# Where the running sums are cleared and the first sixteen records are loaded

## The diff under test

Both record buffers, their semaphores and the function that loads a batch's sixteen records now belong to the scope around the stages. POOL clears `acc` at the end of its program in the item list stage. SP loads the first batch's records in that stage, as soon as DVE has written `start_i`, and waits for the broadcast of `base` after that. DVE's clear of `acc` and SP's first load are gone from the edge loop's programs.

```diff
--- before.py
+++ after.py
@@ -188,6 +188,15 @@
             return at
 
         edges_ctx = ctx.enter_context(ExitStack())
+        rec = [sb(edges_ctx, f"rec{w}", [P, BT, RC]) for w in range(2)]
+        rec_in = [sem(f"rec_in{w}") for w in range(2)]
+
+        def load_records(sp, batch, w, of=range(NI)):
+
+            for u in of:
+                k0 = sp.value_load(start_i[0:1, ds(batch * NI + u, 1)], min_val=0, max_val=EDGES)
+                sp.dma_start(rec[w][:, u * G:(u + 1) * G, :].rearrange("p j c -> p (j c)"),
+                             rec_d[ds(k0, ITEM), :].rearrange("(p j) c -> p (j c)", j=G)).then_inc(rec_in[w], 16)
         er = sb(edges_ctx, "er", [P, BLOCKS + 1, HT])
         bm = sb(edges_ctx, "bm", [P, 8, HT])
         base = sb(edges_ctx, "base", [P, ITEMS], BF16)
@@ -202,7 +211,7 @@
         junk = sb(start_ctx, "junk", [P, COLS])
         thr = sb(start_ctx, "thr", [P, BLOCKS])
         cnt = sb(start_ctx, "cnt", [P, BLOCKS + 1])
-        cnt_ok, signs_ok = sem("cnt_ok"), sem("signs_ok")
+        cnt_ok, signs_ok, start_ok = sem("cnt_ok"), sem("signs_ok"), sem("start_ok")
 
 
         with ExitStack() as st:
@@ -532,6 +541,8 @@
                     sp.dma_start(blk_d.unsqueeze(0), blk_f[:, :]).then_inc(blk_out, 16)
                     sp.wait_ge(blk_out, 16)
                     sp.dma_start(base[:, :], blk_d.partition_broadcast(P)).then_inc(base_in, 16)
+                    sp.wait_ge(start_ok, 1)
+                    load_records(sp, 0, 0)
                     sp.wait_ge(base_in, 16)
 
                 @block.gpsimd
@@ -543,6 +554,8 @@
                                        pattern=[[1, BLOCKS]], channel_multiplier=-1).then_inc(b_const, 1)
                     pool.iota(w_iota[:, :], pattern=[[1, ITEMS]], base=0, channel_multiplier=0,
                               allow_small_or_imprecise_dtypes=True).then_inc(b_const, 1)
+                    pool.memset(acc[:, :, :, :], 0.0).then_inc(pool_step, 1)
+                    pool.wait_ge(pool_step, 2)
                 @block.vector
                 def _(dve):
                     signs = cnt[:, 1 + ACT_COUNTS.start:1 + BLOCKS:2]
@@ -570,7 +583,8 @@
                         at = slice(g * HI, (g + 1) * HI)
                         dve_steps(dve.scalar_tensor_tensor(start_f[:, at], w_iota[0:1, at], float(ITEM), ps_b[0:1, g * 512:g * 512 + HI],
                                                            ALU.mult, ALU.add))
-                    dve_steps(dve.tensor_scalar(start_i[:, 0:ITEMS], start_f[:, :], float(EDGES), None, ALU.min))
+                    dve.tensor_scalar(start_i[:, 0:ITEMS], start_f[:, :], float(EDGES), None, ALU.min).then_inc(start_ok, 1)
+                    dve.wait_ge(start_ok, 1)
 
                 @block.tensor
                 def _(pe):
@@ -598,7 +612,6 @@
         with ExitStack() as st:
             rows = sb(st, "rows", [P, ROW_ITEMS * G, FD])
             idx = [sb(st, f"idx{w}", [P, BT], I32) for w in range(2)]
-            rec = [sb(st, f"rec{w}", [P, BT, RC]) for w in range(2)]
             prep_f = [sb(st, f"prep_f{w}", [P, 2 * BT]) for w in range(2)]
             rel_b = sb(st, "rel_b", [BT, P], U8)
             pen_s = sb(st, "pen_s", [2 * BT, P])
@@ -675,7 +688,7 @@
                  "term_used", "scored", "xs_ps", "ends_ok", "ends_ps", "linked", "carry_ps", "tops_ok", "back_ps", "less_max", "p_ok", "exp_ok",
                  "less_ok", "scale_ok", "rescaled", "msg_ok", "square_ok", "hot_ok", "acc_done", "added", "e3_const"))
             pen_ok = sem("pen_turned")
-            rec_in, dst_row_in, pen_in = ([sem(f"{n}{w}") for w in range(2)] for n in ("rec_in", "dst_row_in", "pen_in"))
+            dst_row_in, pen_in = ([sem(f"{n}{w}") for w in range(2)] for n in ("dst_row_in", "pen_in"))
             gathered = [sem(f"gathered{q}") for q in range(2 * QUADS)]
 
             def after(eng, s, value):
@@ -751,18 +764,11 @@
             with nc.Block() as block:
                 @block.sync
                 def _(sp):
-                    def load_records(batch, w):
-
-                        for u in range(NI):
-                            k0 = sp.value_load(start_i[0:1, ds(batch * NI + u, 1)], min_val=0, max_val=EDGES)
-                            sp.dma_start(of_item(rec[w], u).rearrange("p j c -> p (j c)"),
-                                         rec_d[ds(k0, ITEM), :].rearrange("(p j) c -> p (j c)", j=G)).then_inc(rec_in[w], 16)
-
                     def records(i, w):
 
                         after_apart(sp, idx_ok, batches(i, w, 1, 2))
                         after_apart(sp, taken_ok, batches(i, w, 1, 2))
-                        load_records(batches(i, w, 1, 3), 1 - w)
+                        load_records(sp, batches(i, w, 1, 3), 1 - w)
 
                     def penalties(i, w):
 
@@ -788,7 +794,6 @@
                         if is_batch(i, w, 2):
                             targets(i, w)
 
-                    load_records(0, 0)
                     all_slots(slot)
                     sp.wait_ge(rec_in[0], 16 * NI * (BATCHES // 2))
 
@@ -1091,7 +1096,6 @@
                     step(dve.memset(links[0:HEADS, NI:NI + 1], -BIG))
                     step(dve.memset(links[0:HEADS, 17 + NI:18 + NI], -BIG))
                     step(dve.memset(drop[:, :], 0.0))
-                    step(dve.memset(acc[:, :, :, :], 0.0))
 
                     def prepare(i, w):
 
@@ -1333,7 +1337,7 @@
                     pool.iota(pad[:, DIM + 3:RW], pattern=[[0, 1]], base=ROWS, channel_multiplier=1,
                               allow_small_or_imprecise_dtypes=True).then_inc(r_const, 1)
                     pool.memset(not_above[:, :], 0.0).then_inc(pool_step, 1)
-                    pool.wait_ge(pool_step, 2)
+                    pool.wait_ge(pool_step, 3)
 
                     pool.affine_select(out=not_above[:, :], in_=not_above[:, :], compare_op=ALU.is_ge, fill=-1.0, base=-1,
                                        pattern=[[1, P]], channel_multiplier=-1).then_inc(r_const, 1)
```

## What the kernel has to compute

```python
feat_src = (layernorm(x) @ W_n).reshape(N, 8, 32)
el, er = einsum(feat_src, attn_l), einsum(feat_src, attn_r)      # (N, 8, 4)
em     = einsum(edge_attr_16, attn_m)                            # (E, 8, 4)
e      = leaky_relu(((el[src] + er[dst] + em) * mask).sum(-1) / 3)
a      = softmax of e over the edges that share a target
x      = x + segment_sum(feat_src[src] * a, dst)
x      = x + sum over the two chosen experts of gate * (silu(h @ w1) * (h @ w3)) @ w2, h = layernorm(x)
```

## The kernel as it stood

| | us |
|---|---|
| median of 3 runs | 3472.74 |
| lowest, highest | 3472.57, 3478.86 |
| the profiled execution's own time | 3473.81 |
| span of its profile | 3471.9 |
| busy PE / DVE / POOL / ACT | 2794.1 / 1945.9 / 1896.6 / 1656.9 |
| row gathers (L806), busy / idle before them | 1574.4 / 542.7 |
| first and last row gather begin at | 219.8 / 2299.8 |

### Its profile

How to read it: one execution, slowest core, us unless ns; L and a number is a source line. 1 busy time by engine, 2 the same in 40 slices (tenths; PEclk the granted TensorE clock), 3 DMA queues, 4 the chain that set the end, 5 groups by cost and what they waited for, 6 DMA issues and landing times. The chain is left out here.

```text
span 3471.9 us, 58291 instructions
## 1 busy us (share of the span) xinstructions
PE 2794.1 (80%) x12566; PEld 2176.5 (63%) x12567; DVE 1945.9 (56%) x5345; ACT 1656.9 (48%) x3724; POOL 1896.6 (55%) x1978
## 2 busy tenths in 40 slices
PE   4628887888888887888888788775469999999996
PEld 2317666667666766666666666654447777777774
DVE  5726777777677777777677777658712222222221
ACT  4716665666666666656666656643212222222221
POOL 2337777777777777777777777733721111111111
PEclk9857888888888788888888888876579999999998
DMA  9937666666666666555555555566631211121123
GB/s 275 311 89 198 181 182 181 165 180 187 176 171 181 180 169 180 160 149 148 148 147 154 149 149 148 132 72 212 221 115 30 32 32 31 31 32 32 31 32 92
DMA packets 310414, 476.09 MB, mean 137 GB/s; under 512 B 162487, under 2 KB 231940, under 8 KB 306990
## 3 DMA queue, kind: packets, MB, share of 16 engines
q0 software_dynamic: 104608, 305.74, 34.7%
q1 hardware_dynamic: 183310, 121.91, 12.6%
q10 hardware_dynamic: 22224, 45.46, 4.2%
HBM read 392.22 MB, written 87.08 MB: 138 GB/s over the span
## 5 line engine op out<-in xcount | busy, mean ns | idle before, releaser
L806 POOL DMA_INDIRECT rows<-table,idx x1664 | 1574.4, 946 | 542.7 <-issue 465.8
L857 PE MATMUL ps_acc<-rows,hot 128*128 128x264 f32 x3328 | 1127.2, 471 | 82.0 <-DVE acc L1212 41.8
L857 PEld LDWEIGHTS ps_acc<-rows,hot 128*128 128x128 f32 x3328 | 685.8, 228 | 182.4 <-issue 90.3
L842 PEld LDWEIGHTS ps_term<-er,hot_t 128*128 128x128 f32 x3328 | 580.1, 229 | 256.0 <-issue 196.9
L842 PE MATMUL ps_term<-er,hot_t 128*128 x3328 | 544.9, 292 | 128.2 <-ACT hot_t L992 95.7
L1648 POOL DMA_INDIRECT x_dram<-acc,to x105 | 161.7, 1540 | 751.8 <-ACT acc L1664 751.8
L1198 DVE TENSOR_TENSOR rows<-rows,ps_p 128x512 f32<-128x512 f32 x832 | 566.3, 681 | 6.1 <-ACT ps_p L1014 0.7
L1003 ACT ACTIVATE hot<-iota_row,neg_rel 128x128 f32<-128x128 f32 x1664 | 547.1, 389 | 32.7 <-PE ps_acc L857 20.7
L1736 PE MATMUL ps_h<-w,acc 128*128 x1680 | 529.3, 458 | 0.5 <-ACT acc L1655 0.5
L1212 DVE TENSOR_TENSOR acc<-acc,ps_acc 128x264 f32 x832 | 355.2, 427 | 221.0 <-issue 88.4
L1736 PEld LDWEIGHTS ps_h<-w,acc 128*128 128x128 f32 x1680 | 302.8, 190 | 158.7 <-issue 36.5
(11 more groups left out here) (265 smaller groups left out, 2919.9 us busy)
## 6 DMA issues: line engine op xcount, KB each, us to landing
rows<-table,idx POOLq DMA_INDIRECT x1664
dst_row<-rel_d SPq DMA_DIRECT2D x52, 512.0 KB
rec<-rec_d SPq DMA_DIRECT2D x832, 24.0 KB
rec_d<-acc POOLq DMA_DIRECT2D x16, 1050.0 KB, 8.2
acc<-slots_x SPq DMA_DIRECT2D x105, 130.0 KB, 2.1
acc<-in_edge_attr_dram SPq DMA_DIRECT2D x16, 700.0 KB
w_t<-w_new ACTq DMA_DIRECT2D x16, 682.0 KB
w<-w_t ACTq DMA_DIRECT2D x8, 1364.0 KB, 7.8
```

The costliest lines, as they stand in the source:

```text
L806: pool.indirect_dma_start(rows[:, in_ring(k) + j, :], None, table, bass.IndirectOffsetOnAxis(ap=idx[w][:, t:t + 1], axis=0)).then_inc(gath ...
L842: last = pe.matmul(ps_term[s % 2][:, t * HT:(t + 1) * HT], hot_t[s % 2][:, t, :], flat(er[:, ds(b, 1), :]), start=False, stop=(t == QT - 1))
L857: last = pe.matmul(ps_acc[(k1 - 1) % SUM_BANKS][:, 0:PW], hot[m // QI % 2][:, m % QI * G + j, :], rows[:, in_ring(i * (2 * NI) + at) + j, ...
```

## Expected

The prediction took the row gathers, following one another by issue, to bound the kernel, so a later first gather (1.5 to 4.3 us) delays the end equally: 3472.7 + 3 = 3475.7 us, range 3471.0 to 3480.5.

## Timing with the edit

About level: a run takes 0.36% more time than it did.

The changed kernel took 3485.87 us (median of 8 runs, 3484.09 to 3487.47) against 3472.8 us before (median of 8 runs, among them the three that give 3472.74 us ahead): a ratio of 1.0036, 95% interval 1.0025 to 1.0047, or 13 us more (9 to 16 by the interval). The predicted range ended at 3480.5 us.

What follows compares the result with a forecast made beforehand.

Steps and rivals of the forecast that it cites:

- the gathers pass a later start on in full: Edge loop: row gathers follow one another by issue alone, so a moved gather start moves the kernel's end by about as much.
- taking the clear off DVE gains nothing: Before the first gather: DVE's 11.06 us clear was hidden behind the record loads, so removing it saves nothing.
- the record loads in the earlier stage: Item list stage: engines leave only near 215.8 us, DVE's set-up follows, so gathers start 1.5 to 4.3 us later.
- The 2.8 us issue gap: Start of the edge loop: the gap once ahead of DVE's clear would perhaps come with the 2.7 us set-up.
- POOL's clear was placed beside DVE's list at no cost: Item list stage: POOL's clear takes about 11.5 us, from about 183.7 to 195.3, before the list is done at 197.4.
- the collision: Item list stage: POOL's clear and DVE's list operations delay each other some 5 us, giving 3482 us; chance 0.15 slower by over 0.2%.

## Looking back

### Why the kernel became slower, and why the prediction missed it

**The main cause.** POOL's 11.09 us clear of the running sums now runs beside DVE's making of the item list, and DVE's multiply of 832 numbers a partition, one of the first steps of that list and 0.59 us long before, takes 11.09 us: it finishes only 0.45 us behind the clear. The start list is done 10.5 us later from the stage's begin (25.38 us instead of 14.88), and everything up to the first row gather waits for that list. With the same clear on POOL held back until the list was done, the multiply took 0.59 us again and the kernel 3472.66 us, 1.0004 times the kernel before (interval 0.9995 to 1.0014, no difference; the kernel before took 3470.51 us in the runs beside it). With the clear alone moved and the record loads left in the edge loop, the kernel was still slower by 0.28% (3481.74 us, interval 0.19 to 0.38%).

**Why the multiply waits, and what did not.** With the clear in place and the multiply and the comparison written with two tensor inputs (1.02 and 1.08 us, not 0.59 and 0.65), neither was held up, and the kernel took 3472.88 us (1.0006, interval 0.9997 to 1.0016). The reduction between them, with one tensor input and 1.07 us for 832 numbers, was not held up either. What waits is the form that handles 832 numbers in 0.59 us, 1.4 a ns, where the others handle 0.8. The Trainium skill, page SBUF — State Buffer, section "Who interferes with whom", states such a rule: a DVE operation in a mode that uses two ports and a GpSimd operation exclude each other for the whole instruction, the one that starts second blocks, and a two-input DVE operation does not collide with a GpSimd one that only writes. The traces agree: the clear began at 183.07 and the multiply at 183.52, and the multiply's end followed the clear's; the two-input operations beneath the clear were not held up. The opposite order, a fast DVE operation that starts before POOL's, was not looked into. That the reason is the ports is the page's statement; the runs show which form waits and for how long.

**Right: the gathers pass a later start on in full.** The prediction read from POOL's small waits for PE that the gathers run by issue. From the first gather to the last there are 2080.0 us before and 2079.8 after, though the first began at 231.1 us where it began at 219.8.

**Right: taking the clear off DVE gains nothing.** In the kernel before, DVE had finished the clear and then still idled 2.58 us for the first batch's records. With the clear held back behind the list, off DVE and in nobody's way, the kernel was no faster than before (1.0004), though it has the moved record loads too.

**Right in direction, at the low end in size: the record loads in the earlier stage.** The prediction gave 1.5 to 4.3 us. The stage now ends only when the loads have been issued, 18.4 us behind the list, as the prediction had it, and DVE's set-up (2.7 us, hidden before) follows it. From the list to the first gather it took 23.83 us where it took 22.34: 1.5 us, and the two other kernels with the moved loads took 23.82 us each. No whole time shows these 1.5 us apart from the scatter. The 2.8 us issue gap that stood ahead of DVE's clear did not come back: the first use of the records began at 228.51 us, 0.04 us behind the set-up's end. Why the gap was there before stays open.

**The step that failed: POOL's clear was placed beside DVE's list at no cost.** The prediction put the clear on POOL at about 11.5 us, from about 183.7 to 195.3, and took the start list to be done at 197.4 as before. The clear's own duration and place were nearly right (11.09 us, 183.07 to 194.16). But its price for DVE was put at nothing in the sum, and no row was given that shows the two engines side by side without loss. The prediction did name the collision, as the way to a clear slowdown with 3482 us and a chance of 0.15 on over 0.2% slower, but at some 5 us and without a working; DVE's own work in that stretch of the kernel before adds up to 5.15 us. The price was all that was left of the clear: the multiply waited for its end and came out 11.09 - 0.59 = 10.5 us longer. The sum by the traces is 10.5 + 1.5 = 12.0 us, inside the interval of the measured 13 us (9 to 16).

### What to carry to other kernels

Before long work is moved to POOL, list the DVE operations that will run beside it, and take from the trace how many numbers a ns a partition each handles. Here the one at 1.4 waited for all that was left of POOL's instruction, and those at 0.7 to 0.8 did not wait; one 0.59 us operation on the chain cost 10.5 us. The runs show this for a POOL instruction that only writes. Place POOL's work where DVE is idle or works in slower forms; here that was behind the list, under the record loads. Loads that are moved into an earlier stage also end that stage later, so the set-up of the next stage, hidden before, comes into the open (1.5 us here).

### What the runs showed of the hardware

- A DVE operation held up by POOL is not shown as idle: it has a busy row of 11.09 us for work of 0.59 us, and DVE's waits list nothing for it. An instruction much longer than its own kind at the same shape is the sign.
- The slower form was the quicker one here: 1.02 us with two inputs against 11.09 us in the fast form, beneath the same clear.
- POOL and DVE cleared the same 13,200 numbers a partition in the same time: 11.09 and 11.06 us. POOL's was not lengthened by the two-input operations beside it.
